# Where the node blocks of the last phase stand: beside the relation stage alone

## The chip, the cores and the metric

The kernel runs on one core of a Trainium2 chip. The metric is the device time of one execution in microseconds, lower being better. The engines have names of their own here: PE is TensorE, DVE is VectorE, ACT is ScalarE, POOL is GpSimd, SP is SyncE, which issues most transfers.

## The reference

Four layers of a graph network, each added to the running state `x` of 50,000 nodes by 128 numbers, with 12,500 edges sorted by destination. Each layer first normalizes and rectifies `x`.

```python
edge_index = jnp.stack([src, dst])
h = jnp.maximum(_layernorm(x), 0.0); x = x + cheb_twice(h, edge_index, ...)       # layer 0
h = jnp.maximum(_layernorm(x), 0.0); x = x + gated_unit(h, src, dst, ...)         # layer 1
h = jnp.maximum(_layernorm(x), 0.0); x = x + film(h, src, dst, edge_type_4, ...)  # layer 2
h = jnp.maximum(_layernorm(x), 0.0); x = x + neighbours(h, edge_index, ...)       # layer 3

# film: for each edge, by its relation r of four
m = (h @ W_rel[r])[src];  gamma, beta = split((h @ film_rel[r])[dst])
h_new = segment_sum(relu(gamma * m + beta), dst) + h_bias + h @ loop_w
# neighbours
neigh = segment_sum(h[src], dst) @ W_neigh.T + b_neigh;  out = neigh + h @ W_self.T + b_self
```

The last phase of the kernel computes layers 2 and 3.

## The kernel before

Most nodes have no edge that ends in them. For these a layer needs only the dense part, so the kernel takes all nodes in 98 node blocks of 512 rows and computes them as if no edge reached them. The rows of edges are computed apart, in edge blocks, and the nodes that edges reach are written over the result at the end by indirect stores (the scatter).

The last phase has these stages, in the order of the edge side:

- `weights` loads the weights.
- `f` (class `Film`, 25 edge blocks of 512, two places to a block) is the relation stage. GpSimd brings the source rows of a block with four indirect loads (`bring`, L1804) and mends them with four more (`mend`, L1813). VectorE and ScalarE normalize sources and destinations, TensorE turns them, VectorE masks them by relation (L1834), TensorE multiplies with the relation weights (`relate`, L1921, 32 matmul records a block) and with the film weights (`films`, L1931), and the messages go out to DRAM.
- `totals4` and `totals5` handle nodes whose edges spread too far. They branch on a value and have nothing to do here.
- `d2` (28 blocks of 4 x 112 rows) adds up the messages by destination: SP loads a window of messages (L393) and the rows to add to (L388), TensorE multiplies the window by a matrix of ones and zeros (L623), VectorE adds (L495), SP stores (L402).
- `s3` (25 blocks) is the last source stage: SP loads rows, GpSimd mends them with four indirect loads a block (`bring`, L434), then normalization, turn (L604), lift (L565), a matmul with `W_neigh` (L628), an eviction (L572) and a store of the messages (L405).
- `d3` (28 blocks) is the last destination stage. It ends in the scatter (L445), four indirect stores a block, and its first scatter waits for all node stores.
- `n` (class `LastNodes`, 98 blocks) is the node side, both layers of one block. For each layer: statistics and small VectorE work (L194 to L240), `apply` on ScalarE (L246, four pieces), `turn` on TensorE into the one bank `n_t` (L2037), `lift` on ScalarE (L2017), `multiply` on TensorE (L2046, L2048) and `add` on VectorE (L1998). SP loads (L1974) and stores (L1981).

Every engine has an instruction queue that runs in order, and the order is written out here by a plan. A stage with `count` blocks has `count * stride + last_lag` places; each step of a stage has a lag, and at place p the step works on the block whose position plus lag is p. The plan is one list of places of all stages, and each engine walks it and emits its steps. A node block is thus loaded at its place, has its layer 0 added eight places of `n` later and its layer 1 added fifteen places later.

The function `woven` makes the list. It sums a weight `each` for the edge places up to and with the stage `until`, and puts node places in front of edge places in proportion:

```python
for stage, count, each, most in edge:
    total += count * each
    if stage == until:
        break
...
due = min(int(work / total * nodes), most if most is not None else nodes, nodes)
plan += [(name, n) for n in range(done, due)]
```

There are 114 node places, 64 places of `f`, 1 of `totals4`, 32 of `d2`, 35 of `s3`, 1 of `totals5` and 37 of `d3`.

Of the kernel before, what the change touches and what calls it, by code (L numbers as in the profile page):

```python
# [2127 lines left out]
def places(name, stage):  # L2128
    return [(name, i) for i in range(stage.count * stage.stride + stage.last_lag)]


def woven(edge, nodes, name, until):


    plan, done, work, total = [], 0, 0.0, 0.0
# [5 lines that stand above are left out]
        for i in range(count):  # L2141
            due = min(int(work / total * nodes), most if most is not None else nodes, nodes)
            plan += [(name, n) for n in range(done, due)]
            done = max(done, due)
            plan.append((stage, i))
            work += each
    return plan + [(name, n) for n in range(done, nodes)]


def run_phase(blk, plan, stages):  # L2150
    counts = {name: (stage.count, stage.stride) for name, stage in stages.items()}

    @blk.sync
    def _(sp):
        weave(plan, {name: stage.sync(sp) for name, stage in stages.items()}, counts)
        for stage in stages.values():
            stage.finished(sp)

    @blk.gpsimd
    def _(pool):  # L2160
        weave(plan, {name: stage.gpsimd(pool) for name, stage in stages.items()}, counts)

    @blk.vector
    def _(dve):
        weave(plan, {name: stage.vector(dve) for name, stage in stages.items()}, counts)

    @blk.scalar
    def _(act):
        weave(plan, {name: stage.scalar(act) for name, stage in stages.items()}, counts)

    @blk.tensor
    def _(pe):
        weave(plan, {name: stage.tensor(pe) for name, stage in stages.items()}, counts)
# [90 lines left out]
def third_phase(nc, c, args, dram, out):  # L2264
    with Bench(nc, "c") as w:
        names = ("w_rel", "w_film", "loop_w", "W_neigh", "W_self")
        c.weights_in(w, names)
        p_f = w.ps("p_f", (P, 2 * BLK))
        p_t, p_u, p_m, n_t, n_y0, n_y1 = (w.ps(n) for n in ("p_t", "p_u", "p_m", "n_t", "n_y0", "n_y1"))
        arena = w.sb("arena", [P, 41 * BLK])  # L2270
        film_room = Room(arena[:, :])
        regs, sums = {}, Totals.semaphores(w)
        E, D, N = c.tiles // TPB, c.side_tiles // TPB, c.node_blocks
        W, B = {n: t[:, :] for n, t in c.weights.items()}, c.bias
        st = {}
        st["weights"] = LoadWeights(w, c, args, names)
        st["f"] = Film(w, film_room, c, E, dram.n_x2, dram.d_x2[0:c.wide, :], dram.d_x2, dram.s_x3, dram.d_u, (p_t, p_u, p_m, p_f))
        e = EdgeBuffers(w, Room(arena[:, :]), p_t, p_u, p_m)
        st["totals4"] = Totals(w, c, sums, st["f"], p_u, regs)
        st["d2"] = RowStage(w, c, e, "d2", SIDE, D, before=st["f"], norm=False, extra=dram.d_u, sums=c.msg, out=dram.d_x3)  # L2280
        st["s3"] = RowStage(w, c, e, "s3", P, E, before=st["d2"], source=dram.s_x3, mend=(dram.d_x3, c.mend_at),
                            message=W["W_neigh"], message_out=c.msg)
        st["totals5"] = Totals(w, c, sums, st["s3"], p_u, regs)
        st["n"] = LastNodes(w, c, N, dram.n_x2, out, c.tail, (n_t, n_y0, n_y1))
        st["d3"] = RowStage(w, c, e, "d3", SIDE, D, before=st["s3"], source=dram.d_x3, extra=dram.d_x3, sums=c.msg,
                            update=W["W_self"], bias=B["b_last"], scatter=out, scatter_after=st["n"].finished)
        each = {"weights": 0, "f": 7, "totals4": 8, "d2": 3, "s3": 5, "totals5": 8, "d3": 5}
        edge = [(name, len(places(name, st[name])), each[name], None) for name in ("weights", "f", "totals4", "d2", "s3", "totals5", "d3")]
        plan = woven(edge, len(places("n", st["n"])), "n", "totals5")
        run_phase(w.block(), plan, st)  # L2290


def build(nc, args, out):
# [24 lines left out]
    with ExitStack() as ctx:  # L2318
        def sb(name, shape, dt=F32):
            return ctx.enter_context(nc.sbuf_tensor(name, shape, dt))  # L2320

        T, S, D, N = c.tiles, c.side_tiles, c.side_tiles // TPB, c.node_blocks
        c.bias = {name: sb(f"bias_{name}", [P, BLK], BF16)[:, :] for name in ("h_bias", "b_last")}
        c.g_ih, c.g_hh, c.g_sum, c.g_all = (sb(n, [P, 3]) for n in ("g_ih", "g_hh", "g_sum", "g_all"))
        c.total, c.ident, c.ones, c.shifted = sb("total", [P, 1]), sb("ident", [P, P]), sb("ones", [P, P]), sb("shifted", [P, SIDE])
        c.unit_rows, c.minus_half, c.spread = sb("unit_rows", [P, P], BF16), sb("minus_half", [P, TPB]), sb("spread", [1, 1], I32)
        c.src_row, c.write_at, c.dst_value, c.at_src = (
            sb("src_row", [P, T], I32), sb("write_at", [P, S], I32), sb("dst_value", [P, T]), sb("at_src", [P, T, 2]))
        c.same = sb("same", [P, S, SIDE])
        c.same_flat = c.same[:, :, :].rearrange("p j e -> p (j e)")  # L2330
        c.slow_line, c.slow_pair, c.slow_total = sb("slow_line", [P, P], I32), sb("slow_pair", [P, P]), sb("slow_total", [P, P])

        first_phase(nc, c, args, x, dram)
        second_phase(nc, c, args, dram)
        third_phase(nc, c, args, dram, out)
# [44 lines left out]
```

How the kernel before makes its waits and increments, by code:

```python
    def wait(self, eng, b):  # L85
        eng.wait_ge(self.of(b), self.starts[b % self.depth] + 16 * self.parts * (b // self.depth + 1))
# [16 lines left out]
    def wait(self, eng, n):  # L103
        eng.wait_ge(self.sem, self.start + n)
# [565 lines left out]
        def run(b):  # L670
            self.before.finished(sp)
            with sp.If(self.c.spread_on(sp, "sp", self.regs) != 0):
                sp.dma_start(self.messages(), c.msg[HALO:HALO + self.tiles * P, :].rearrange("(t p) d -> p t d", p=P)).then_inc(
                    self.msg_loaded, 16)
                with sp.Fori(0, self.tiles) as j:
                    sp.wait_ge(self.line_free, j + (self.nth * (n + 1) + 1))
                    sp.sem_inc(self.settled, 1)
                    sp.dma_start(self.line[:, :], c.dst_line[:, bass.ds(j * P, P)].to_broadcast([P, P])).then_inc(self.line_loaded, 16)
                    sp.wait_ge(self.lifted, j + (self.nth * (n + 1) + 2))
                    sp.sem_inc(self.settled, 1)
                    sp.dma_start(c.msg[bass.ds(j * P + HALO, P), :], self.total[:, :]).then_inc(self.placed, 16)
                sp.wait_ge(self.placed, 16 * (n + 1) * (self.nth + 1))
                sp.wait_ge(self.rebuilt, self.nth + 1)
# [5 lines left out]
        def run(b):  # L689
            with dve.If(self.c.spread_on(dve, "dve", self.regs) != 0):
                dve.sem_inc(self.line_free, 1)
                dve.wait_ge(self.msg_loaded, 16 * self.nth + 16)
                with dve.Fori(0, n) as j:
# [361 lines left out]
        def run(b):  # L1055
            act.wait_ge(self.ready, 1)
```

## Time and profile before

| what | value |
|---|---|
| median of the runs (3) | 3143.4 us, from 3137.67 to 3148.03 |
| the profiled execution | 3149.93 us, its span 3148.2 us |
| busy, share of the span | PE 77%, DVE 67%, ACT 59%, POOL 40% |
| last phase | from about 1944 us to the end |

The span goes from the first to the last instruction. A busy share is an average over phases with different limits, so the stages of the last phase have to be read one at a time.

### The profile page before, as it was taken

The numbers are of one execution on the slowest core, as the hardware profiler recorded it, in microseconds if no ns is written. First come the engines' busy times: TensorE is split into PE (matmuls) and PEld (weight loads), VectorE is DVE, ScalarE is ACT, GpSimd is POOL, SyncE is SP. The second block draws the span as 40 slices with busy tenths as digits, with TensorE's granted clock in tenths as the row PEclk, the third lists the DMA queues.
The fourth block names the chain that finished last, engine by engine and source line by source line (L and its number), as shares of the span: only waits on it lengthen the run. The fifth ranks groups of instructions, "written<-read, shape, count | busy, mean of one in ns | idle before, by whom it ended". The sixth has DMA issues, their size and how long they took to land. (4 is left out here: it accounts for less than half of the span.)

```text
span 3148.2 us, 52159 instructions
## 1 busy us (share of the span) xinstructions
PE 2409.2 (77%) x14940; PEld 1935.2 (61%) x14940; DVE 2099.0 (67%) x8317; ACT 1863.1 (59%) x4725; POOL 1247.5 (40%) x1194
## 2 busy tenths in 40 slices
PE   4578517777679968899999994788989887866573
PEld 0156406666668836666777662687878786755463
DVE  7757516566336638998888996677777775755351
ACT  0169608877567647665555663556665655667551
POOL 5767770076570068521111223643333000065066
PEclk9889759989899979999999997799999998978887
DMA  2456516578799945554444443333433325933382
GB/s 69 116 168 187 172 49 191 176 209 254 217 267 252 291 138 173 162 170 133 138 141 131 139 150 127 86 113 111 121 110 111 98 88 145 288 111 115 108 216 81
DMA packets 613113, 481.81 MB, mean 153 GB/s; under 512 B 50794, under 2 KB 501605, under 8 KB 612820
## 3 DMA queue, kind: packets, MB, share of 16 engines
q1 hardware_dynamic: 580052, 446.87, 48.0%
q0 software_dynamic: 32768, 31.53, 4.3%
q8 instruction: 124, 2.03, 0.3%
q14 instruction: 169, 1.38, 0.1%
HBM read 285.17 MB, written 213.95 MB: 159 GB/s over the span
## 5 line engine op out<-in xcount | busy, mean ns | idle before, releaser
L246 ACT ACTIVATE c_n_hn<-c_n_x,c_n_ln_shift,c_n_ln_rstd 128x128 f32<-128x128 f32 x784 | 322.8, 482 | 261.4 <-issue 253.2
L234 POOL TENSOR_TENSOR b_g_ln_rstd<-b_g_ln_var,minus_half 128x4 f32<-128x4 f32 x126 | 154.7, 1228 | 490.7 <-DVE b_g_ln_var L218 490.7
L434 POOL DMA_INDIRECT c_arena<-d_x,at_src x100 | 99.6, 996 | 379.3 <-DMA c_arena<-s_x 351.5
L2037 PE MATMUL c_n_t<-ident,c_n_hn 128*128 128x128 f32 x784 | 135.3, 301 | 147.7 <-ACT c_n_hT L2017 104.8
L1834 DVE SCALAR_TENSOR_TENSOR c_arena<-c_arena 128x512 f32<-128x512 int32 x200 | 125.0, 687 | 140.2 <-ACT c_arena L1867 140.1
L1709 PE MATMUL b_p_y<-b_center,b_g_eT 128*128 128x128 f32 x1008 | 199.2, 280 | 6.7 <-DVE b_g_eT L1547 6.7
L2037 PEld LDWEIGHTS c_n_t<-ident,c_n_hn 128*128 128x128 f32 x784 | 97.4, 154 | 167.1 <-issue 157.0
L1650 ACT ACTIVATE b_g_zn<-b_p_y,b_g_ln_rstd 128x128 f32<-128x128 f32 x504 | 144.1, 372 | 94.2 <-POOL b_g_ln_rstd L234 94.0
L1710 PE MATMUL b_p_y<-b_center,b_g_nT 128*128 128x128 f32 x1008 | 196.1, 277 | 0.0
L434 POOL DMA_INDIRECT b_e_x<-d_x,at_src x100 | 112.0, 1120 | 206.4 <-DMA b_e_x<-s_x 179.2
L434 POOL DMA_INDIRECT a_e_x<-in_x,a_side_row x112 | 109.5, 978 | 198.5 <-DMA msg<-a_e_msg 164.6
L1804 POOL DMA_INDIRECT c_arena<-n_x,src_row x100 | 104.9, 1049 | 208.2 <-DVE c_arena L1842 150.5
L1931 PE MATMUL c_p_f<-c_w_w_film,c_arena 128*128 128x256 f32 x800 | 176.8, 379 | 0.0
L1631 ACT ACTIVATE b_g_zT<-b_p_z,g_all 128x512 f32<-128x512 f32 x126 | 85.1, 676 | 150.2 <-PE b_p_z L1693 83.7
L1709 PEld LDWEIGHTS b_p_y<-b_center,b_g_eT 128*128 128x128 f32 x1008 | 153.2, 190 | 32.7 <-DVE b_g_eT L1547 29.1
L246 ACT ACTIVATE a_n_hn<-a_n_x,a_n_ln_shift,a_n_ln_rstd 128x128 f32<-128x128 f32 x392 | 165.4, 535 | 12.6 <-DVE a_n_ln_shift L240 12.6
L194 DVE BATCH_NORM_STATS2 c_n_ln_stats<-c_n_x 128x6 f32<-128x128 f32 x784 | 160.9, 278 | 12.2 <-DMA c_n_x<-n_x 12.0
L626 PE MATMUL a_e_p_y<-a_w_W,a_e_hT 128*112 128x128 f32 (+1 forms) x848 | 166.1, 278 | 0.0
L246 ACT ACTIVATE a_n_h<-a_n_y,a_n_ln_shift,a_n_ln_rstd 128x128 f32<-128x128 f32 x392 | 165.1, 532 | 0.0
L1931 PEld LDWEIGHTS c_p_f<-c_w_w_film,c_arena 128*128 128x128 f32 x800 | 150.1, 190 | 19.4
L1710 PEld LDWEIGHTS b_p_y<-b_center,b_g_nT 128*128 128x128 f32 x1008 | 152.9, 191 | 0.0
L445 POOL DMA_INDIRECT out<-c_arena,write_at x112 | 105.7, 944 | 111.0 <-DVE c_arena L495 79.6
(276 smaller groups left out, 7703.4 us busy)
## 6 DMA issues: line engine op xcount, KB each, us to landing
n_x<-a_n_y SPq DMA_DIRECT2D x98, 256.0 KB
n_h<-a_n_h SPq DMA_DIRECT2D x98, 256.0 KB, 3.5
b_g_h<-n_h SPq DMA_DIRECT2D x98, 256.0 KB, 3.0
b_g_x<-n_x SPq DMA_DIRECT2D x98, 256.0 KB, 3.6
n_x<-b_g_y SPq DMA_DIRECT2D x98, 256.0 KB, 2.0
c_n_x<-n_x SPq DMA_DIRECT2D x98, 256.0 KB, 3.0
a_n_x<-in_x SPq DMA_DIRECT2D x97, 256.0 KB, 3.7
out<-c_n_y SPq DMA_DIRECT2D x97, 256.0 KB, 3.2
```

The lines of the kernel that those rows point to most:

```text
L194: last = self.nc.vector.bn_stats(self.m.stats[0:self.rows, b % self.depth, t], x[:, t])
L234: self.nc.gpsimd.tensor_tensor(self.part(self.m.rstd, b)[:, 0], self.part(self.m.var, b)[:, 0], minus_half[0:self.rows, :], ALU.pow).then_ ...
L246: last = self.nc.scalar.activation(out[:, t], x[:, t], ACT.Relu, bias=self.column(self.m.shift, b, t), scale=self.column(self.m.rstd, b, t))
L434: nc.gpsimd.indirect_dma_start(out=self.x(b)[:, t], out_offset=None, in_=table, in_offset=bass.IndirectOffsetOnAxis(ap=column(b * TPB + t) ...
L445: nc.gpsimd.indirect_dma_start(out=self.scatter, out_offset=bass.IndirectOffsetOnAxis(ap=self.c.write_at[0:self.rows, i:i + 1], axis=0), i ...
L626: last = nc.tensor.matmul(to, self.hT(b)[:, self.cols(t)], self.update, start=False, stop=t == TPB - 1)
L1650: last = nc.scalar.activation(self.zn[0:n, i % self.GD, t], self.p_y[i % 2][0:n, t * P:(t + 1) * P], ACT.Copy, scale=self.ln.m.rstd[0:n, i ...
L1709: nc.tensor.matmul(to, self.eT[:, i % self.ED, part], c.center[:, :], start=True, stop=False)
L1710: last = nc.tensor.matmul(to, self.nT[:, i % self.ND, part], c.center[:, :], start=False, stop=True)
L1834: last = nc.vector.scalar_tensor_tensor(self.hm[k][:, q], self.rel[:, b % self.DR], float(q), self.hT[k][:, b % self.DH], ALU.is_equal, AL ...
L1931: last = nc.tensor.matmul(self.p_f[:, t * 2 * P:(t + 1) * 2 * P], self.hm[1][:, q, t * P:(t + 1) * P], c.weights["w_film"][:, q * 2 * P:(q ...
L2037: last = nc.tensor.transpose(self.p_t[:, t * P:(t + 1) * P], self.hn[k][:, b % self.DN, t], c.ident[:, :])
```

## The change

The last argument of `woven` in the last phase, the stage up to which node places are spread, goes from `totals5` to `f`. All 114 node places then stand among the 64 places of `f`, mostly two in front of one. Before, 69 stood there, 15 or 16 among those of `d2` and the rest among those of `s3`. `totals4`, `d2`, `s3` and `totals5` have none after the change; `d3` had none before.

```diff
         each = {"weights": 0, "f": 7, "totals4": 8, "d2": 3, "s3": 5, "totals5": 8, "d3": 5}
         edge = [(name, len(places(name, st[name])), each[name], None) for name in ("weights", "f", "totals4", "d2", "s3", "totals5", "d3")]
-        plan = woven(edge, len(places("n", st["n"])), "n", "totals5")
+        plan = woven(edge, len(places("n", st["n"])), "n", "f")
         run_phase(w.block(), plan, st)
```

## Rows read from the trace of the kernel before

**Rows 1.** Busy time of each engine by stretch, then granted clock, DMA share, GB/s.
```profile
1944.00:2652.00 708.00, 587.18 (x3813) 535.53 (x3814) 494.90 (x1952) 407.84 (x1033) 204.19 (x199) 0.90 0.37 109
2652.00:2742.00 90.00, 76.09 (x586) 66.97 (x583) 64.33 (x254) 60.64 (x154) 0.00 (x0) 1.00 0.98 282
2742.00:2978.00 236.00, 149.19 (x925) 134.50 (x925) 117.92 (x615) 162.69 (x417) 99.58 (x100) 0.85 0.36 111
2978.00:3137.00 159.00, 88.00 (x588) 80.47 (x588) 62.69 (x336) 62.11 (x168) 105.73 (x112) 0.78 0.66 165
2042.40:2138.30 95.90, 87.14 (x570) 79.32 (x569) 71.13 (x272) 57.12 (x144) 43.77 (x44) 0.93 0.40 115
...
2288.20:2318.30 30.10, 25.32 (x171) 22.86 (x170) 21.43 (x83) 18.73 (x48) 8.11 (x8) 0.94 0.38 108
```

**Rows 2.** The node side's adds, L1998, by stretch: DVE busy (count), clock, DMA.
```profile
1944.00:2652.00 708.00, 82.22 (x119) 0.90 0.37 109
2652.00:2742.00 90.00, 18.21 (x27) 1.00 0.98 282
...
2042.40:2138.30 95.90, 11.05 (x16) 0.93 0.40 115
2138.30:2169.70 31.40, 4.15 (x6) 0.89 0.37 113
...
2138.30:2541.20 402.90, 48.42 (x70) 0.94 0.37 107
```

**Rows 3.** Timeline in the relation stage: start, duration, engine, idle before and its end.
```profile
2302.31 0.57 ACT L2017 ACTIVATE c_n_hT<-c_n_t 128x512 f32<-128x512 f32 x1
...
2303.74 1.65 ACT L246 ACTIVATE c_n_hn<-c_n_x,c_n_ln_shift,c_n_ln_rstd 128x128 f32<-128x128 f32 x4 [0.86 <-issue]
...
2306.69 1.65 ACT L246 ACTIVATE c_n_hn<-c_n_x,c_n_ln_shift,c_n_ln_rstd 128x128 f32<-128x128 f32 x4 [0.81 <-issue]
```

**Rows 4.** The relation matmuls, L1921, by stretch: PE and weight loads, busy (count).
```profile
2042.40:2138.30 95.90, 14.91 (x128) 14.55 (x129) 0.93 0.40 115
...
2138.30:2541.20 402.90, 59.78 (x513) 58.46 (x513) 0.94 0.37 107
```

**Rows 5.** Timeline of POOL at the start of the relation stage.
```profile
1953.10 0.99 POOL L1813 DMA_INDIRECT c_arena<-d_x,at_src  x1 [5.72 <-DMA c_arena<-n_x,src_row]
...
1965.56 1.01 POOL L1813 DMA_INDIRECT c_arena<-d_x,at_src  x1 [2.36 <-DMA c_arena<-n_x,src_row]
```

**Rows 6.** All relation matmuls: durations in ns, first and last start.
```profile
L1921 PE MATMUL c_p_m<-c_w_w_rel,c_arena x800: 274/275/422, 1995.8 to 2587.2; 128*128 128x128 f32 x160
```

**Rows 7.** Transfers from 2652 to 2742 us, and one line of the issues.
```profile
DMA packets 41048, 25.35 MB, mean 282 GB/s; under 512 B 1648, under 2 KB 37744, under 8 KB 41039
...
c_n_x<-n_x SPq DMA_DIRECT2D x13, 256.0 KB, 4.8
```

**Rows 8.** Timeline of POOL in `s3`: the first and the last mend, one between.
```profile
2749.17 0.99 POOL L434 DMA_INDIRECT c_arena<-d_x,at_src  x1 [308.43 <-DMA c_arena<-s_x]
...
2833.80 1.00 POOL L434 DMA_INDIRECT c_arena<-d_x,at_src  x1 [6.01 <-DMA c_arena<-s_x]
...
2918.59 1.00 POOL L434 DMA_INDIRECT c_arena<-d_x,at_src  x1 [0.30 <-issue]
```

**Rows 9.** Timeline in `s3`: lifts of two neighbouring places.
```profile
2934.52 0.57 ACT L565 ACTIVATE c_arena<-c_p_t 128x512 f32<-128x512 f32 x1
...
2937.32 0.60 ACT L565 ACTIVATE c_arena<-c_p_t 128x512 f32<-128x512 f32 x1
```

**Rows 10.** Issues from 2742 to 2978 us: us to landing of the mends.
```profile
c_arena<-d_x,at_src POOLq DMA_INDIRECT x100, 2.5
```

**Rows 11.** Timeline of DVE in `d3`: the statistics of its first block.
```profile
2981.96 0.87 DVE L194 BATCH_NORM_STATS2 c_e_ln_stats<-c_arena 112x6 f32<-112x128 f32 x4 [4.65 <-DMA c_arena<-d_x]
```

**Rows 12.** Timeline of PE in `d3`: the first matmul of its first block.
```profile
2991.01 0.63 PE L618 MATMUL c_p_u<-bias_b_last,unit_rows 128*112 128x512 bf16 x1
```

**Rows 13.** Timeline of POOL in `d3`: one scatter.
```profile
3000.55 0.94 POOL L445 DMA_INDIRECT out<-c_arena,write_at  x1 [0.30 <-issue]
```

## Prediction

> **What bounds the kernel now.** I read the page first, then the sums by stretch, to find what limits each stage of the last phase [rows 1]. From 1944 to 2652 us the relation stage `f` runs with node places between its own: TensorE is busy 587 of 708 us, the DMA share is 0.37. From 2652 to 2742 the sums stage `d2` runs with a DMA share of 0.98: it is bound by transfers. From 2742 to 2978 `s3` runs with no engine above 163 of 236 us and DMA at 0.36; from 2978 to 3137 `d3` runs with no nodes beside it, and GpSimd issues its 112 scatters.
>
> The second view counts the adds at L1998 by stretch [rows 2]. A node block has two, one for each layer; I call one add with its normalization, turn and matmul a half. Of 2 x 98 = 196 halves 119 are over at 2652, 27 fall beside `d2`, and the other 50 beside `s3`; `d3` has none.
>
> The third view is the timeline of a doubled node place in the relation stage [rows 3]. The reader is to see a ring between ScalarE and TensorE: the lift of layer 1 at 2302.31 lets TensorE turn layer 0, the apply of layer 0 follows at 2303.74, then its lift and the turn of layer 1, and the apply of layer 1 ends at 2308.34. Each waits for the one before (`n_t` is one bank, `n_hn` one buffer a layer), so a node place can't be shorter than about 6.0 us, although ScalarE's part of it is four pieces of 0.57, 1.65, 0.57 and 1.65 us, 4.4 us.
>
> **The change.** It alters only the order in which `woven` interleaves. There are 114 node places (98 blocks and 16 of lag) and 64 places of `f`. Before, `total` is 64 x 7 + 8 + 32 x 3 + 35 x 5 + 8 = 735, so `f` has 448/735 x 114 = 69 node places beside it. After, `total` is 448 and all 114 stand there, 1.78 to a place instead of 1.09. No instruction or transfer is added or dropped; 77 halves move ahead of `d2`.
>
> *What they cost in the relation stage.* Film blocks (32 matmuls at L1921, two places of `f`) with the usual two node blocks take 95.9 us for four, 24.0 us each [rows 2, 4]. Three film blocks have a third node block (six adds instead of four): 31.4 us the first [rows 2], 30.1 the second [rows 1], the third like the second. Over the whole stretch from 2138.3 to 2541.2 there are 16 film blocks (513 matmuls) with 70 adds, so three node blocks more than 32: 402.9 - 16 x 24.0 = 18.9 us, 6.3 each, with the slack of the next block given back. The ring gives 6.0 and a small root besides. I take 6.2 us a node block, 3.1 a half: 77 x 3.1 = +239 us. The new stage has nothing but such doubled and single places, so the row that prices one more is the nearest there is.
>
> Bounds of this term. Below: ScalarE's 4.4 us plus 0.2 for roots, if all else hid, 38.5 x 4.6 = +177. Some hides in any case: before its first matmuls `f` is fed by GpSimd, which takes 12.5 us for the eight indirect loads of a block [rows 5]; the stage's first places, from there to the first film matmul at 1995.8 [rows 6], leave engines idle in which node work may fit, at most those 43 us less the six halves there already (19), so -24; I take -8, nearer nothing because VectorE's in-order wait for the same loads holds the nodes up too. Above: 7.4 us, the longest of the three blocks: 38.5 x 7.4 = +285. The term is +231 (153 to 285). Everything else of a node place moves along: its load and store on SP's queue are already at most a place ahead of the adds, GpSimd has no node work, and transfers stay light: 24.0 us at 115 GB/s and 1.56 x 0.52 MB more in 33.7 us are 106 GB/s, against 282 in `d2`.
>
> *What `d2` gives back.* It stays bound by transfers, but loses the nodes'. In 90 us 25.35 MB moved at 282 GB/s [rows 7]; 13 node loads and as many stores of 256 KB are 6.8 MB of it. `d2` itself moves, for each of 28 blocks, a window of 128 x 4 rows, an extra and a store of 112 x 4, at 512 bytes a row: 28 x (256 + 224 + 224) KB = 20.2 MB, 72 us at that rate: -18. If the smaller pieces of `d2` move more slowly than the nodes' long ones it is about -10; if its place chain allowed more than that rate, -25.
>
> *What `s3` gives back.* GpSimd's four mends of a block follow each other every 1.30 us, 5.2 us a block, in the first eight blocks; later it sits idle before them, up to 6 us, waiting for `s_x` loads that SP issues only after node stores [rows 8]. The first mend starts at 2749.2, the last at 2918.6. Without nodes, 25 x 5.2 = 130 us end at 2879. Two places of `s3` with no node place between stand at 2934.5 and 2937.3, 2.8 us apart [rows 9]: so the stage's own chain is shorter than 5.2, and the mends bind. The tail after the last mend: landing 2.5 us [rows 10], then from the statistics to the first matmul five places, which `d3` alone takes in 2991.0 - 2982.0 = 9 us [rows 11, 12], then matmul, eviction and store, some 5 us: `s3` ends at about 2896 instead of 2977. That is -81 (-90 with a shorter tail, -60 if the mends are as uneven as 6 us a block).
>
> *`d3`* has no nodes before either; its scatters follow each other at 1.24 us [rows 13], and 112 of them take 139 of its 159 us: 0. The wait for the nodes' last stores ahead of the first scatter is over long before.
>
> Sum: +231 - 18 - 81 = +132. The profiled execution took 3149.9 us (span 3148.2 and 1.7 around it), which gives 3282. The runs shown have a median 6.5 below the profiled one; I don't subtract it, and say 3282.
>
> **A rule against the change.** The Trainium skill, Perfetto Trace Analysis, section Optimization Strategy, says that where the most-contended engine changes over a kernel, interleaving the regimes may help. The rows agree: `d2` is held by transfers and `s3` by GpSimd, and node work beside them cost some 99 us for 77 halves, 2.6 us a block, where the relation stage charges 6.2. The change takes the regimes apart. By the rule the sign is the same as by the rows; it gives no size.
>
> **Rivals.**
> 1. *TensorE is the bound of the relation stage, and only its time counts.* For it: 87 of 96 us busy [rows 1]. A third node block adds 25.3 - 87.1/4 = 3.5 us of TensorE time. Then 38.5 x 3.5 = +135 and the result 3149.9 + 135 - 99 = 3186. Against: those three blocks grew by 6 us, not 3.5, and the TensorE share fell in them from 0.91 to 0.84. The Trainium skill, Perfetto Trace Analysis, section Identifying the Most-Contended Engine, would start at TensorE too, and measures its headroom by weight loads; these are busy 79 of the 96 us, so the trace leaves some.
> 2. *The other side: TensorE's gaps swallow the moved halves.* TensorE idles 121 us in the relation stage, and the halves need 135: +14 - 99 gives 3065, faster. It decides as soon as a moved node block costs less than 99/38.5 = 2.6 us. Against it are all three third blocks, with 6 us or more, in stretches with the same idle time.
> 3. *`s3` doesn't shorten.* If the wait of GpSimd for `s_x` were not due to node places but to `s3`'s own chain through SP, the 81 us stay: 3363. For it: the idle time before the mends is ended by loads [rows 8]. Against: the first eight blocks run with none, and seven blocks of buffer lie ahead.
>
> **Chances.** Forecast with its bounds 0.82; rival 1 0.06; rival 2 0.03; rival 3 0.07; something else 0.02. The forecast's terms at their low ends give 3150 + 177 - 24 - 25 - 90 = 3188, at their high ends 3150 + 285 - 10 - 60 = 3365; both ends together are unlikely, so the range is 3215 to 3345. A difference of 0.3% (9 us) is about what a measurement of this kernel can tell from no change: faster 0.02, within 0.02, slower 0.96.
>
> **What would show it.** Right: the relation stage, from its first load to the first window load of `d2`, grows by some 230 us, with film blocks of about 24.0 + 1.56 x 6.2 = 33.7 us and a TensorE share below 0.9; `d2` takes some 72 us at the same rate; mends in `s3` run at 5.2 us without gaps and it takes about 150 us; `d3` is unchanged. Wrong: film blocks under 30 us (TensorE alone, or its gaps, set the price), or mends with gaps although no node place is left.

## The result and the profile after

The changed kernel takes 3303.4 us (median of 4 runs, 3301.25 to 3306.49), the kernel before 3145.1 beside it: ratio 1.0508, 95% interval 1.0486 to 1.0529. It is 5% slower. The profiled execution took 3301.25 us with a span of 3298.5, 150.3 us more than before.

The busy time by stretch of the kernel after, with stretches cut where its stages change: columns as in [rows 1].

```profile
1948.80:2888.00 939.20, 730.84 (x4720) 670.52 (x4798) 619.08 (x2515) 565.86 (x1428) 201.69 (x199) 0.91 0.33 99
...
2894.00:2974.00 80.00, 57.35 (x224) 48.41 (x224) 19.38 (x28) 0.00 (x0) 0.00 (x0) 0.50 0.92 244
2974.00:3129.00 155.00, 65.73 (x300) 56.69 (x300) 43.57 (x275) 68.33 (x175) 99.75 (x100) 0.59 0.34 96
3129.00:3288.00 159.00, 83.11 (x588) 75.79 (x588) 62.77 (x336) 62.33 (x168) 105.63 (x112) 0.83 0.64 164
2063.00:2850.00 787.00, 634.50 (x4141) 583.72 (x4207) 529.46 (x2115) 481.38 (x1212) 137.78 (x136) 0.93 0.32 97
```

The relation stage has grown from some 710 us to 940 and holds all the node work. `d2` and `s3` are shorter, with ScalarE idle in `d2` and no node instruction in either. The node side's adds by stretch, columns as in [rows 2], show that all 196 stand ahead of `d2`:

```profile
1948.00:2894.00 946.00, 135.44 (x196) 0.91 0.33 100
2063.00:2850.00 787.00, 113.38 (x164) 0.93 0.32 97
```

The relation matmuls of the same stretch, columns as in [rows 4]:

```profile
2063.00:2850.00 787.00, 86.33 (x740) 84.51 (x741) 0.93 0.32 97
```

740 matmuls are 23.1 film blocks, 34.0 us each, with 164/2/23.1 = 3.5 node blocks each. TensorE is busy 634 of 787 us, 0.81, against 87 of 96 before [rows 1]: more nodes beside the stage made its busiest engine idler. The timeline shows the ring of [rows 3] unchanged, here the second of two node places in a row:

```profile
2349.25 0.57 ACT L2017 ACTIVATE c_n_hT<-c_n_t 128x512 f32<-128x512 f32 x1
...
2349.97 0.63 PE L2037 MATMUL c_n_t<-ident,c_n_hn 128*128 128x128 f32 x4 [2.56 <-ACT c_n_hT L2017]
...
2350.68 1.65 ACT L246 ACTIVATE c_n_hn<-c_n_x,c_n_ln_shift,c_n_ln_rstd 128x128 f32<-128x128 f32 x4 [0.86 <-issue]
2352.24 0.57 ACT L2017 ACTIVATE c_n_hT<-c_n_t 128x512 f32<-128x512 f32 x1
...
2352.91 0.63 PE L2037 MATMUL c_n_t<-ident,c_n_hn 128*128 128x128 f32 x4
...
2353.63 1.65 ACT L246 ACTIVATE c_n_hn<-c_n_x,c_n_ln_shift,c_n_ln_rstd 128x128 f32<-128x128 f32 x4 [0.81 <-issue]
```

From the lift at 2349.25 to the end of the second apply at 2355.28 are 6.03 us, as before. Each piece waits for the one above it, and TensorE stood idle 2.56 us for the lift.

In `s3` GpSimd's mends now run through: its timeline at the first and the last mend (the kernel before waited up to 6 us between blocks, [rows 8]).

```profile
2979.82 1.00 POOL L434 DMA_INDIRECT c_arena<-d_x,at_src  x1 [334.46 <-DMA c_arena<-s_x]
2981.13 1.00 POOL L434 DMA_INDIRECT c_arena<-d_x,at_src  x1 [0.31 <-issue]
...
3108.77 1.00 POOL L434 DMA_INDIRECT c_arena<-d_x,at_src  x1 [0.30 <-issue]
```

100 mends in 130 us, 1.30 us apart. What the prediction had not seen is `d2`. Its timeline in the kernel after:

```profile
2924.81 0.69 DVE L495 TENSOR_TENSOR c_arena<-c_p_u,c_arena 112x512 f32<-112x512 f32 x1 [2.14 <-PE c_p_u L623]
...
2925.55 2.05 PE L623 MATMUL c_p_u<-c_arena,same 128*112 128x128 f32 x8 [0.78 <-DVE c_arena L495]
...
2927.64 0.69 DVE L495 TENSOR_TENSOR c_arena<-c_p_u,c_arena 112x512 f32<-112x512 f32 x1 [2.14 <-PE c_p_u L623]
```

The matmuls of a block write the one bank `p_u`, the add reads it, and the next block's matmuls wait for the add: 2.05 + 0.69 and two hand-overs are 2.83 us a block, and in these places neither engine waits for a transfer. Over the whole stage TensorE waited 20.4 us for adds and 6.9 us, in two waits, for a window of messages. TensorE's granted clock is 0.50 over the whole stage, the lower of its two levels (1.2 GHz); with nodes it was 1.00 [rows 1].

The profiled executions, cut at the first source load of `f`, the first matmul of `d2`, the first mend of `s3` and the first statistics of `d3`, all in us. The first column is the part ahead of the last phase, which no kernel here touches; it varies by 14 us from run to run.

| kernel | before the phase | `f` | `d2` | `s3` | `d3` to the end | median | ratio to before |
|---|---|---|---|---|---|---|---|
| before | 1942.4 | 712.6 | 94.2 | 232.8 | 166.3 | 3145.1 | 1 |
| after | 1946.8 | 947.4 | 85.6 | 153.3 | 165.4 | 3303.4 | 1.0508 |
| after, two `n_hn` | 1938.5 | 765.8 | 86.0 | 153.5 | 165.5 | 3116.2 | 0.9896 |
| before, two `n_hn` | 1932.8 | 605.1 | 91.3 | 168.7 | 165.3 | 2969.1 | 0.9431 |
| until `d2` | 1945.0 | 856.6 | 96.4 | 154.2 | 166.2 | 3221.3 | 1.0227 |
| after, two banks in `d2` | 1939.7 | 950.7 | 75.0 | 152.4 | 165.2 | 3287.7 | 1.0446 |
| after, half the mends | 1942.9 | 951.1 | 85.7 | 93.0 | 165.7 | 3242.3 | 1.0313 |
| two `n_hn`, `f` at 5 | 1947.0 | 570.9 | 97.2 | 190.6 | 166.1 | 2969.7 | 0.9441 |
| two `n_hn`, `s3` at 8 | 1939.3 | 568.8 | 88.1 | 205.2 | 165.3 | 2970.0 | 0.9446 |

### The profile page after: what moved, and what is told of

Its sections match the earlier page's. It is cut to its first block and busy times, and to the rows that moved or that the text cites. A ratio compares the mean times of both kernels' runs of the same rounds, so it can differ in the third digit from the quotient of the medians.

```text
span 3298.5 us, 52013 instructions
## 1 busy us (share of the span) xinstructions
PE 2431.8 (74%) x14794; PEld 1965.1 (60%) x14940; DVE 2103.5 (64%) x8317; ACT 1865.8 (57%) x4725; POOL 1248.1 (38%) x1194
## 5 line engine op out<-in xcount | busy, mean ns | idle before, releaser
L434 POOL DMA_INDIRECT c_arena<-d_x,at_src x100 | 99.7, 997 | 364.6 <-DMA c_arena<-s_x 334.5
L434 POOL DMA_INDIRECT b_e_x<-d_x,at_src x100 | 112.1, 1121 | 208.6 <-DMA b_e_x<-s_x 181.1
L434 POOL DMA_INDIRECT a_e_x<-in_x,a_side_row x112 | 109.7, 979 | 197.9 <-DMA msg<-a_e_msg 164.1
L1709 PEld LDWEIGHTS b_p_y<-b_center,b_g_eT 128*128 128x128 f32 x1008 | 152.4, 190 | 32.2 <-DVE b_g_eT L1547 28.6
L246 ACT ACTIVATE a_n_h<-a_n_y,a_n_ln_shift,a_n_ln_rstd 128x128 f32<-128x128 f32 x392 | 165.3, 533 | 0.0
L2048 PE MATMUL c_n_y<-c_w_loop_w,c_n_hT 128*128 128x128 f32 x784 | 136.8, 333 | 10.4 <-DVE c_n_x L1998 8.8
```

The costliest lines, as they stand in the source:

```text
L246: last = self.nc.scalar.activation(out[:, t], x[:, t], ACT.Relu, bias=self.column(self.m.shift, b, t), scale=self.column(self.m.rstd, b, t))
L434: nc.gpsimd.indirect_dma_start(out=self.x(b)[:, t], out_offset=None, in_=table, in_offset=bass.IndirectOffsetOnAxis(ap=column(b * TPB + t) ...
L1709: nc.tensor.matmul(to, self.eT[:, i % self.ED, part], c.center[:, :], start=True, stop=False)
L2048: last = nc.tensor.matmul(self.p_y[k][:, t * P:(t + 1) * P], self.hT[k][:, b % self.DH, t * P:(t + 1) * P], c.weights[weight][:, :], start ...
```

## The experiments

**The ring's link taken out, in the changed kernel.** The theory to test is that a node block costs the relation stage 6 us because of the wait of `apply` for the `turn` of the block before, not because of TensorE's time.

```diff
 class LastNodes(Stage):
-    DX, D3, DY, DN, DH = 9, 7, 3, 1, 2
+    DX, D3, DY, DN, DH = 9, 7, 3, 2, 2
```

> The changed kernel with two buffers instead of one for the normalized rows of each node layer. Ring theory: the apply of the next block no longer waits for the turn of the one before, so a link falls out of the ring between ScalarE and TensorE, and a node block costs ScalarE's own 4.6 to 5.2 us instead of 6.2. Film blocks with 3.56 node blocks then take 29 to 31 us instead of 34.3, the stage before the sums shrinks by 60 to 140 us, the later stages stay, and the kernel takes about 3200 us. Rival (TensorE's time is the bound of the relation stage): no change beyond 10 us, 3295 to 3310.

Measured: 3116.2 us, ratio to the kernel before 0.9896 (0.9879 to 0.9912), 187 us under the changed kernel. The relation stage fell by 182 us, the others by less than 1. The rival is out: the same matmuls are done in a shorter stage. The gain is larger than the 60 to 140 us expected. The busy time in the middle of the relation stage, columns as in [rows 1]:

```profile
2100.00:2600.00 500.00, 459.70 (x3325) 423.40 (x3325) 425.38 (x1726) 376.14 (x972) 127.49 (x120) 1.00 0.44 126
```

The counts of L1921 and L1998 in it are 576 and 128, so 18 film blocks of 27.8 us with 3.6 node blocks each (34.0 with one buffer). The granted clock is 1.00 instead of 0.93, and TensorE is busy 0.92 of the stretch. The clock is thus a second difference beside the ring. The two can be told apart in film blocks that ran at 1.00 in both kernels. Here is first a block with three node blocks (6 adds at L1998) and then one with four (8 adds), in the changed kernel:

```profile
2168.34:2197.44 29.10, 23.63 (x166) 21.64 (x169) 21.11 (x82) 18.73 (x48) 8.45 (x8) 1.00 0.34 102
2684.57:2719.57 35.00, 27.07 (x193) 24.63 (x195) 24.93 (x102) 22.99 (x58) 0.00 (x0) 1.00 0.35 106
```

and the same in the kernel of this experiment:

```profile
2310.52:2335.58 25.06, 23.37 (x170) 21.54 (x169) 21.05 (x88) 18.09 (x47) 8.54 (x8) 1.00 0.44 127
2335.58:2365.20 29.62, 26.66 (x196) 24.52 (x195) 24.88 (x103) 22.44 (x59) 8.47 (x8) 1.00 0.42 125
```

At the same clock the second buffer takes 4.0 and 5.4 us out of these film blocks, most of the 6.2 us between 34.0 and 27.8; the clock has the smaller part. The timeline of two node places in a row:

```profile
2343.23 0.58 ACT L2017 ACTIVATE c_n_hT<-c_n_t 128x512 f32<-128x512 f32 x1
2343.71 1.64 ACT L246 ACTIVATE c_n_hn<-c_n_x,c_n_ln_shift,c_n_ln_rstd 128x128 f32<-128x128 f32 x4
2345.11 0.60 PE L2037 MATMUL c_n_t<-ident,c_n_hn 128*128 128x128 f32 x4
...
2345.75 0.60 ACT L2017 ACTIVATE c_n_hT<-c_n_t 128x512 f32<-128x512 f32 x1 [0.41 <-PE c_n_t L2037]
2346.24 1.64 ACT L246 ACTIVATE c_n_hn<-c_n_x,c_n_ln_shift,c_n_ln_rstd 128x128 f32<-128x128 f32 x4
2346.49 0.63 PE L2037 MATMUL c_n_t<-ident,c_n_hn 128*128 128x128 f32 x4 [0.78 <-ACT c_n_hT L2017]
2347.78 0.58 ACT L2017 ACTIVATE c_n_hT<-c_n_t 128x512 f32<-128x512 f32 x1
```

An apply now follows the lift ahead of it with no idle time, and the turn at 2346.49 runs beside the apply from 2346.24, not ahead of it. From lift to lift two layers take 4.55 us, ScalarE's own work.

**The same edit in the kernel before.** It tells whether the price of the ring was paid there too.

> The kernel before with two buffers instead of one for the normalized rows of each node layer. Ring theory: a film block with two node blocks falls from 24.0 us to about TensorE's own busy time in it, 22 us, that is -50 us in the relation stage; the last source stage loses up to 25; the sums stage is held by its transfers and stays. Kernel about 3075 us (3050 to 3110). Rival (TensorE is the bound already): 3135 to 3150.

Measured: 2969.1 us, ratio 0.9431 (0.9415 to 0.9447): faster than both kernels and 106 us below what was expected. The relation stage lost 107 us instead of 50, the source stage 64 instead of up to 25. Film blocks with two node blocks take 20.2 to 20.4 us (one took 21.5), not the 22 that I took from TensorE's busy time, since that was busy time at a mean clock of 0.93. The stretch from 2050 to 2400:

```profile
2050.00:2400.00 350.00, 340.52 (x2434) 316.25 (x2434) 307.41 (x1176) 244.59 (x632) 146.34 (x133) 1.00 0.46 132
```

TensorE is busy 0.97 of it. Here it is the bound, and the three film blocks with a third node block (24.3 to 24.7 us) show 4.2 us for one more.

**Nodes beside `f` and `d2`, none beside `s3`.**

```diff
-        plan = woven(edge, len(places("n", st["n"])), "n", "f")
+        plan = woven(edge, len(places("n", st["n"])), "n", "d2")
```

> Node places spread over the relation stage and the sums stage, none beside the last source stage. 92 node places stand beside the relation stage and 22 beside the sums. By the prices measured (3.1 us a half in the relation stage, the sums stage covering nearly all of its nodes, the source stage giving back 79): about +130 for 42 halves moved ahead of the sums, +10 to +20 for eight halves more beside the sums, -79: 3205 to 3220 us, with the source stage as short as with the full change (some 153 us from its first mend to the first statistics of the stage behind). Rival (both covers are worth the same for each half): 3250 to 3270, as two thirds of the halves that moved have moved.

Measured: 3221.3 us, just above the 3205 to 3220 expected, ratio 1.0227 (1.021 to 1.0245). The relation stage is 144 us longer than before, `d2` 2, `s3` 79 shorter: some 67 in all by the table, and the rival's 3250 is out. The count of halves was off: 168 adds at L1998 stand ahead of `d2`, against 120 in the kernel before, so 48 halves moved there and not 42, at 3.0 us each, and 29 stand beside `d2`, where 30 had stood. The sums and the source stage of this kernel, columns as in [rows 1]:

```profile
2801.00:2898.00 97.00, 72.28 (x570) 65.22 (x569) 57.16 (x184) 51.01 (x126) 0.04 (x1) 0.97 0.89 249
2898.00:3050.00 152.00, 65.10 (x300) 56.11 (x300) 43.42 (x275) 68.40 (x175) 99.56 (x100) 0.59 0.33 93
```

With nodes beside it `d2` keeps its clock (0.97); `s3` alone falls to 0.59 and takes what it takes after the full change. So the place beside `d2` is the better cover of the two: with this kernel's 29 halves there it takes 96 us, without any 86, some 0.4 us a half. Beside `s3`, in the kernel before, 47 halves cost 79 us, 1.7 each.

**Two banks in turn for `d2`, in the changed kernel.** Add and matmul of neighbouring blocks then need not wait for each other.

```diff
+        self.banks = (e.p_y, e.p_m) if name == "d2" else (e.p_y,)
...
-                if self.updates:
-                    self.y_ready.wait(pe, b)
+            if self.updates and b >= len(self.banks):
+                self.y_ready.wait(pe, b - len(self.banks) + 1)
...
-                    to = e.p_y[0:self.rows, t * P:(t + 1) * P]
+                    to = self.banks[b % len(self.banks)][0:self.rows, t * P:(t + 1) * P]
```

> The changed kernel with two PSUM banks in turn for the sums stage alone. Theory formed from the trace after: without nodes the sums stage is a ring of a matmul group at the half clock (2.05 us) and an add (0.69) on one bank, 2.83 us a block with its waits; with two banks it falls to 2.1 to 2.6 us a block, -6 to -20 us in that stage and 3285 to 3297 in all. Theory of the prediction (transfers bind): 2.83 stays, since the same bytes move.

Measured: 3287.7 us, ratio 1.0446 (1.0429 to 1.0464) against 1.0508, and 75.0 us for `d2` instead of 85.6: both as expected. The ring was the bound. The mean clock of the stage rose too, from 0.50 to 0.65, but in the places shown below the eight matmuls still take 2.0 us, and a block 2.45 instead of 2.83. What binds without it is seen in the timeline:

```profile
2916.43 2.02 PE L623 MATMUL c_p_m<-c_arena,same 128*112 128x128 f32 x8 [0.44 <-DMA c_arena<-msg]
...
2918.88 2.00 PE L623 MATMUL c_p_u<-c_arena,same 128*112 128x128 f32 x8 [0.44 <-DMA c_arena<-msg]
```

and in the stretch as a whole:

```profile
2890.00:2960.00 70.00, 49.09 (x224) 42.15 (x224) 19.36 (x28) 0.00 (x0) 0.00 (x0) 0.65 1.10 279
```

The matmuls now wait for windows, at 279 GB/s, the rate at which the prediction had priced the stage (282). One block is 2.45 us.

**Half of the mends, in the changed kernel.** It asks whether GpSimd's mends hold `s3` once no node stands beside it. The kernel leaves two of four row groups of a block unmended.

```diff
+            self.brings = 2 if name == "s3" else TPB
...
-            for t in range(TPB):
+            for t in range(self.brings):
```

> The changed kernel in which the last source stage mends only two of the four row groups of each block (the rows of the other two keep their unmended values). Theory of the prediction (GpSimd's mends, 5.2 us a block, bind the stage once no node is beside it): the mends fall to 2.6 us a block and the stage is bound by its place chain at the half clock, 3.3 to 4.2 us a place; from the first mend to the statistics of the next stage 105 to 125 us instead of 153, kernel 3255 to 3285. Rival (the stage's own chain through SP's queue binds and the mends only keep step): 5.2 us a block stay, 3295 to 3310.

Measured: 3242.3 us, ratio 1.0313 (1.0287 to 1.0339); `s3` takes 93.0 us instead of 153.3. The mends follow each other as before (the edit moved L434 to L435):

```profile
2979.70 1.00 POOL L435 DMA_INDIRECT c_arena<-d_x,at_src  x1 [336.46 <-DMA c_arena<-s_x]
2981.01 1.00 POOL L435 DMA_INDIRECT c_arena<-d_x,at_src  x1 [0.30 <-issue]
2982.31 0.99 POOL L435 DMA_INDIRECT c_arena<-d_x,at_src  x1 [0.30 <-DMA c_arena<-s_x]
```

The last of the 50 starts 65.5 us after the first, where the last of 100 started after 129.0. 49 steps of 1.30 us are 63.7, so the mends all but bind even at half their number, and the stage's own chain is shorter than I had put it; 105 to 125 us was too much. The expectation had put that chain at the half clock, but from 2980 to 3070 us the granted clock was 0.86, against 0.59 in `s3` of the changed kernel.

**Fewer nodes beside the relation stage, with two buffers.** Two kernels ask whether the better kernel gains by the move opposite to this change.

```diff
-        each = {"weights": 0, "f": 7, "totals4": 8, "d2": 3, "s3": 5, "totals5": 8, "d3": 5}
+        each = {"weights": 0, "f": 5, "totals4": 8, "d2": 3, "s3": 5, "totals5": 8, "d3": 5}
...
-        each = {"weights": 0, "f": 7, "totals4": 8, "d2": 3, "s3": 5, "totals5": 8, "d3": 5}
+        each = {"weights": 0, "f": 7, "totals4": 8, "d2": 3, "s3": 8, "totals5": 8, "d3": 5}
```

> The kernel before with two buffers for the normalized rows, and the weight of the relation stage's places 5 instead of 7: 60 node places beside it instead of 69, 19 beside the sums instead of 15 or 16, 33 beside the last source stage instead of 27. Theory (with the second buffer a node block costs 4.3 us in the relation stage, and GpSimd's 5.2 us a block cover nodes in the source stage): -38 in the relation stage, +5 to +10 in the sums (1.9 us of transfers a block), 0 to +20 in the source stage; 2940 to 2965. Rival (the source stage is full already): 2969 to 2990.

> The kernel before with two buffers for the normalized rows, and the weight of the last source stage's places 8 instead of 5: 60 node places beside the relation stage instead of 69, 14 beside the sums, 38 beside the source stage instead of 27, more than one to a place. Theory: -38 in the relation stage, -2 to 0 in the sums; the source stage's 35 places with 38 nodes need 98 + 38 x 4.3 = 261 us if nothing overlaps and 182 if the mends bind, it now takes 168, so +15 to +60 there; 2945 to 2990. Rival (mends bind still): 2925 to 2945.

Measured: 2969.7 us, ratio 0.9441 (0.9418 to 0.9465), and 2970.0 us, ratio 0.9446 (0.9421 to 0.9471), against 0.9431 with the old weights: no difference. The first lies in the range of its rival (the source stage is full already) and 5 us above the expected one, the second in the expected range. The relation stage gave 34 and 36 us, as expected, and `s3` took back 22 and 37, with 6 more and 3 fewer in `d2`. The profiled executions sum to 6 and 3 us less within the last phase, below what the runs can tell. By halves, 18 left the relation stage in either kernel, at 1.9 and 2.0 us each, and `s3` charged 1.8 for each of its 12 and 20 more: with the ring open the two places have the same price. GpSimd's timeline in `s3` of the second kernel shows a part of where it went:

```profile
2596.13 0.99 POOL L434 DMA_INDIRECT c_arena<-d_x,at_src  x1 [243.63 <-DMA c_arena<-s_x]
...
2732.49 0.99 POOL L434 DMA_INDIRECT c_arena<-d_x,at_src  x1 [1.54 <-DMA c_arena<-s_x]
...
2740.87 0.99 POOL L434 DMA_INDIRECT c_arena<-d_x,at_src  x1 [3.49 <-DMA c_arena<-s_x]
```

The mends wait for loads again: from the first to the last they take 148.7 us, against 128.7 in the kernel with the old weights, which is 20 of the 37 us. The other 17 came after the last mend.

## Why the prediction was right, and which of its terms was off

- *Moved halves in the relation stage.* Predicted +231 us (153 to 285), measured 947.4 - 712.6 = +234.8. The price of a half, 3.05 us, is that of the three film blocks with a third node block, and its cause, the ring, is shown: without one of its links the same 77 halves cost 765.8 - 605.1 = 160.7 us, 4.2 a node block, and at the same clock a film block is 4.0 to 5.4 us shorter. Film blocks of 33.7 us were forecast, 34.0 came; TensorE's share fell below 0.9.
- *`d2`.* This term was mis-sized: predicted -18 us, measured -8.6. The step that failed is "it stays bound by transfers". Without nodes it became a ring of matmul and add on one bank, at the lower clock, 2.83 us a block; with the ring opened it is the 2.45 us of the transfer rate, and the stage takes 94.2 - 75.0 = 19.2 us less than before, so the sum of its bytes was sound and what binds was not. The bounds held -10 for another reason, slower small pieces, which the 279 GB/s of the opened ring, beside the 282 assumed, speaks against. The DMA share, 0.92 with the ring and 1.10 without, did not tell the two apart; the waits did. They would have told it before the change as well. Of the kernel before, from 2652 to 2742 us, at a share of 0.98 (engine, line, what it waited for; us in all, times, longest):

```profile
ACT c_n_hn L246 <- issue: 30.0, 28, 3.0
DVE c_arena L495 <- PE c_p_u L623: 21.9, 15, 3.0
...
PE c_p_u L623 <- DVE c_arena L495: 11.0, 14, 0.8
```

No wait of TensorE, VectorE or ScalarE in that view ends with a transfer, and the waits on the one bank are there already; the kernel before with two `n_hn` moved 301 GB/s in the same stage. So "bound by transfers" was read from the share alone and not shown even before the change; what held the stage then was not tested. The prediction has no term for the clock either. In the kernel before, at 1.00, the eight matmuls of a block took 1.13 us, not 2.05:

```profile
2695.86 1.13 PE L623 MATMUL c_p_u<-c_arena,same 128*112 128x128 f32 x8 [0.78 <-DVE c_arena L495]
```

With that the ring would be some 1.9 us a block (2.83 - 2.05 + 1.13), under the 2.45 of the transfers, so the lower clock is likely a part of the miss. This is an estimate from these rows: no run kept the one bank without nodes at the higher clock.
- *`s3`.* Predicted -81, measured -79.5, with mends at 1.30 us without gaps. Halving them took another 60 us, so the cause is shown. The link that the prediction named, `s_x` loads behind node stores, is the smaller part of the wait of 6.01 us in [rows 8]. SyncE's queue ahead of that mend:

```profile
2818.95 0.36 SPq L381 DMA_DIRECT2D c_arena<-s_x  x1
2826.76 0.38 SPq L405 DMA_DIRECT2D msg<-c_arena  x1
...
2827.73 1.94 SPq L1981 DMA_DIRECT2D out<-c_n_y  x1
2829.71 0.43 SPq L381 DMA_DIRECT2D c_arena<-s_x  x1
```

The queue stood from 2819.3 to 2826.8 for the stage's own message store (L405). Its eviction (L572) started at 2826.16, behind four pieces of a node place in ScalarE's queue; the node store took 1.94 us. At this wait the nodes delay the load, but mostly through ScalarE.
- *`d3`.* Predicted 0, measured -0.9.
- *The rest.* The profiled execution came 19 us above the forecast of 3282: 9.4 from `d2`, 3.8 from the relation stage, 1.5 from `s3`, 4.4 from the untouched part ahead, 1 from the time around the span, less 0.9 in `d3`. The change cost 151 us by the profiled executions and 158 by the medians, against the 132 forecast.
- *Rivals.* TensorE as the bound (3186) falls with the first experiment in the changed kernel, and comes near only once the ring is opened (TensorE busy 0.92 and 0.97), at 4.2 us a node block and not its 3.5. That its gaps would swallow the halves falls by the same times. That `s3` would not shorten falls by the table.
- *The rule on interleaving* of the Trainium skill, Perfetto Trace Analysis, section Optimization Strategy, holds here in sign: taking the node work from beside `d2` and `s3` cost 147 us (0.9896 against 0.9431 of 3150.0) even where the ring was open.

## What to carry to other kernels

Where in-order queues are woven, price a moved piece of work by the period of its own chain in the place that it goes to, read from stretches that already hold one more of it; busy shares gave 135 us where 235 came. What covers a slow stage may also keep its clock up and hide a ring in it, so a stage laid bare has to be looked at anew and not only shortened by the traffic that left. And before work is moved between stages, look for the buffer of depth one in its chain: a second buffer for each of the two layers was worth 180 us here, where no placement that was tried was worth anything. A DMA share of 0.98 did not show here that transfers bind: look whether an engine waits for one.

## What the runs showed of the hardware that was not expected

TensorE kept the lower level, 0.50, for all of `d2` in the kernel after, although it was busy 57 of 80 us, in groups of 2.05 us with 0.78 us between; the same stage with nodes, TensorE busy 76 of 90 us, ran at 1.00 [rows 1]. With the second buffer for the nodes the relation stage went from 0.93 to 1.00 while its TensorE share rose from 0.81 to 0.92, so a part of that gain, the smaller one by the blocks at equal clock, is clock.
